# A decoder's second layer: two attention passes per batch woven into one block, with row maxima found in a pass of their own

## Chip, cores and metric

One core of one Trainium2 chip. The metric is device time of the whole program in microseconds (us), the median over several runs. The profile is one more execution of the same program, recorded by the hardware profiler.

## What is computed

A decoder of two layers on x of 4 batches x 512 rows x 512, with a context `ctx_512` of 4 x 512 x 128, all float32. The first layer (a recurrence over rows, an attention to the context, a two-expert FFN) and the FFN of the second layer (32 experts of which each row takes four, and a shared one) are the same before and after. The second layer's two attentions, cut to what matters:

```python
def _L1_attn_ref(x, w_qkv, w_out, ln_scale, ln_bias):       # 16 heads of 32
    q, k, v = jnp.split(x @ w_qkv, 3, axis=-1)
    ...
    q = layernorm(apply_rope(q, cos, sin), ln_scale, ln_bias)   # over each head's 32
    k = layernorm(apply_rope(k, cos, sin), ln_scale, ln_bias)
    a = jnp.tril(jnp.einsum('bhnd,bhmd->bhnm', q, k) ** 4)
    denom = jnp.sum(a, axis=-1, keepdims=True)
    out = jnp.einsum('bhnm,bhmd->bhnd', a / denom, v)
    return out.transpose(0, 2, 1, 3).reshape(b, n, e) @ w_out

def _L1_xattn_ref(q, k, v, q_norm_w, k_norm_w, w_out):      # 16 query heads, 4 key/value heads
    q = rope(_rms_norm(q, q_norm_w))
    k = rope(_rms_norm(k, k_norm_w))
    scores = jnp.einsum('bgnqd,bgkd->bgnqk', qg, k) / sqrt(32)
    attn = softmax(jnp.where(causal, scores, -1e30))
    out = jnp.einsum('bgnqk,bgkd->bgnqd', attn, v)
    return out... @ w_out.T

x = _layernorm(x + _L1_attn_ref(x, ...), axis=-1)
x = _layernorm(x + _L1_xattn_ref(x, ctx_512, ctx_512, ...), axis=-1)
```

## The kernel before

Each engine runs its own instruction stream: TensorE multiplies into PSUM (`ps`, eight banks of 512 float32 columns on 128 partitions), VectorE, ScalarE and GpSimd work between PSUM and SBUF, and SyncE issues the transfers. Semaphores tell one engine that another is done; a stream stands at its first wait that isn't met, and nothing behind it on that engine can pass.

The **first layer** is one block. Its passes are generators that yield a planned time ahead of each piece of work; `weave` merges such generators, on each engine, in the order of these times. Only the order counts: the times are no delays. So batch b+1's recurrence runs between the matmuls of batch b's FFN. The last stage ends at about 948 us, and the experts of the second layer's FFN begin behind 2077 us with their first transfer.

The **second layer** (`second_layer`) is written otherwise. First a block loads `w_qkv`, `w_oatt`, `w_oxatt` and small constants (L1486 to L1489) and the turned rows `x3T` of batch 0; every engine waits for all. Then a loop over the four batches runs two blocks a turn, `polynomial_pass` and `softmax_pass`, each with a barrier at its end, and the semaphores cleared in between.

`polynomial_pass` projects (L801: for each of four row tiles j, queries, keys and values, 12 matmuls of 128 x 512), turns query and key rows about (rope on VectorE, add and centring on GpSimd, L926; the normalising multiply on VectorE), transposes them into `qT` and `kT`, and then goes through 32 steps: two heads by one key block. A score is key-major, two heads in two row tiles of 32 (L862), into banks 0 to 3 in turns; ScalarE squares it (L915), GpSimd cuts the causal triangle, VectorE squares again, and the products with the values and with ones go, two column tiles of 32 at a time, into banks 4 to 7, as TensorE's order is score n, product n-2. Then `attended` divides, `project_attended` multiplies by `w_oatt` (L105), the residual is added and the rows are normalised (`norm_rows`), and transposed into `x_rowsT`.

`softmax_pass` normalises those rows and the context, turns them, transposes both, and goes through 32 steps: two heads by one *query* tile. A score is row-major (L1069), the causal bias is added by a matmul of `causal_b` with the identity (L1072), VectorE takes the row maximum (L1237), ScalarE takes the exponential with it as a bias (L1167) into `pr`, and since a product needs keys on the partitions, TensorE turns each 128 x 128 tile of probabilities back (L1084, 160 a batch), ScalarE and VectorE copy them out of PSUM into `pT` (L1174, L1244), and the products (L1099) put numerators and denominators of a pair into four column tiles. It divides by a reciprocal made with ScalarE (L1181) and by VectorE, multiplies by `w_oxatt`, adds the residual (L1266), normalises, transposes, and stores `x5T` (L1279); the next batch's `x_inT` is loaded at L1272.

## Time and profile before

| | |
|---|---|
| median of 3 runs | 2966.58 us (2966.18 to 2972.49) |
| the profiled execution | 2965.11 us, its span 2963.6 us |
| TensorE (PE) busy | 2571.5 us, 87% of the span |
| VectorE (DVE), ScalarE (ACT), GpSimd (POOL) busy | 45%, 24%, 26% |
| granted TensorE clock, mean | 0.90 of 2.4 GHz |
| first layer | 0 to about 948 us |
| the four batches of the second layer | start near 971, 1240, 1517 and 1799 us; last store at 2070 us |

The span is what the profiler recorded of the program; the time of the execution is 1.5 us longer. PEld is TensorE's weight load, which runs beside the multiply. "Clock" is what share of full speed TensorE was granted. A line with "<-" reads output, arrow, inputs, by the program's buffer names; `x32` counts instructions, a float32 matmul being two.

### The profile page before, as it was taken

How to read it: one execution, taken by the hardware profiler on the slowest of the kernel's cores; microseconds unless marked ns; L12 is line 12 of the kernel's file. 1: busy time of each engine (PE TensorE's matmuls, PEld its weight loads, DVE VectorE, ACT ScalarE, POOL GpSimd, SP SyncE). 2: the span in 40 equal slices, each digit the busy share in tenths (PEclk: the TensorE clock that was granted, in tenths of full speed). 3: DMA queues.
4: the chain of work that ended last, by engine and by line, in shares of the span. 5: the costliest groups of instructions: out<-in, count | busy, mean ns of one | idle time of the engine just before them, and what ended most of it. 6: DMA issues, size and time to landing. Idle time of an engine off the chain costs nothing. (4 is left out here: it accounts for less than half of the span.)

```text
span 2963.6 us, 31911 instructions
## 1 busy us (share of the span) xinstructions
PE 2571.5 (87%) x9777; PEld 1198.3 (40%) x9778; DVE 1341.9 (45%) x2107; ACT 723.8 (24%) x1503; POOL 758.1 (26%) x789
## 2 busy tenths in 40 slices
PE   4569989999996798887989797978899899999987
PEld 1133443443443334433433343334344355555533
DVE  3747539529501366446544654554220122222237
ACT  1021130220211235333523342344100011111122
POOL 4617228038010211032012102210062022222245
PEclk7579989989998897998899798979899999999998
DMA  6401042041032100100010001000541156656446
GB/s 230 143 0 54 22 128 75 0 148 37 0 114 96 43 1 15 47 1 15 1 47 0 15 1 47 1 15 23 208 160 67 51 175 200 226 183 193 147 123 193
DMA packets 133701, 240.32 MB, mean 81 GB/s; under 512 B 11969, under 2 KB 64321, under 8 KB 133601
## 3 DMA queue, kind: packets, MB, share of 16 engines
q1 hardware_dynamic: 108000, 155.01, 16.0%
q0 software_dynamic: 25600, 83.91, 8.5%
q8 instruction: 71, 1.16, 0.2%
q14 instruction: 30, 0.24, 0.0%
HBM read 224.99 MB, written 88.21 MB: 106 GB/s over the span
## 5 line engine op out<-in xcount | busy, mean ns | idle before, releaser
L449 POOL TENSOR_TENSOR u<-xpT,dbc 128x512 f32<-128x512 f32 x224 | 291.6, 1331 | 87.2 <-DMA dbc<-delta_rows 63.0
L492 DVE TENSOR_TENSOR_SCAN h<-ps,u 128x512 f32<-128x512 f32 x256 | 290.9, 1196 | 36.3 <-POOL u L449 36.3
L1963 PE MATMUL ps_expert<-w_gu,rowsT 128*128 x768 | 268.1, 493 | 5.9 <-DMA w_dn<-in_w_dn 5.9
L801 PE MATMUL ps<-w_qkv,x_inT 128*128 128x512 f32 x384 | 183.7, 637 | 53.6 <-PEq L1482 27.4
L1983 PE MATMUL ps_expert<-w_dn,hT_exp 96*128 x384 | 180.8, 593 | 0.6 <-DVE hT_exp L2022 0.6
L923 POOL TENSOR_TENSOR sq<-sq,r_rows 128x1024 f32<-128x1024 f32 x16 | 37.6, 2348 | 551.0 <-DVE r_rows L950 551.0
L1963 PEld LDWEIGHTS ps_expert<-w_gu,rowsT 128*128 128x128 f32 x768 | 139.6, 192 | 85.0 <-issue 8.8
L985 DVE TENSOR_TENSOR sq<-sq 128x1024 f32<-128x1024 f32 (+3 forms) x128 | 105.6, 835 | 135.8 <-POOL sq L932 135.8
L332 PE MATMUL ps<-h,ones_at 128*32 128x512 f32 x512 | 82.1, 719 | 86.1 <-DVE h L492 86.1
L1237 DVE TENSOR_REDUCE nmx<-ps 128x2 f32<-128x256 f32 (+3 forms) x128 | 105.5, 824 | 110.7 <-PE ps L1072 109.4
L1167 ACT ACTIVATE pr<-ps,nmx 128x128 f32<-128x128 f32 (+3 forms) x256 | 120.7, 522 | 125.8 <-DVE nmx L1237 125.8
L2059 POOL DMA_DIRECT2D expert_out<-y_exp x96 | 52.3, 545 | 351.7 <-ACT y_exp L2037 345.3
L801 PEld LDWEIGHTS ps<-w_qkv,x_inT 128*128 128x128 f32 x384 | 77.8, 207 | 146.4 <-issue 146.4
L915 ACT ACTIVATE sq<-ps 128x1024 f32<-128x1024 f32 (+3 forms) x128 | 89.6, 703 | 164.6 <-PE ps L862 164.4
L637 PE MATMUL ps<-xT,w_1a 128*128 128x512 f32 x256 | 126.9, 629 | 0.6 <-ACT hT L685 0.6
L1084 PE MATMUL ps<-ident,pr 128*128 128x128 f32 x640 | 114.6, 304 | 14.2 <-ACT pT L1174 8.5
L1069 PE MATMUL ps<-x_rowsT,qT 32*128 32x384 f32 (+3 forms) x512 | 124.3, 567 | 2.7 <-ACT qT L1150 2.7
L2017 DVE TENSOR_TENSOR h_exp<-silu,ps_expert 128x192 f32<-128x192 f32 x96 | 34.0, 354 | 204.1 <-ACT silu L2043 204.1
L932 POOL TENSOR_SCALAR_AFFINE_SELECT sq<-sq 128x256 f32<-128x256 f32 x128 | 59.6, 467 | 249.4 <-ACT sq L915 249.4
L652 PE MATMUL ps<-w_0b,hT 128*128 128x512 f32 x256 | 122.3, 610 | 0.0
L637 PE MATMUL ps<-xT,w_0a 128*128 128x512 f32 x256 | 120.2, 600 | 0.0
L652 PE MATMUL ps<-w_1b,hT 128*128 128x512 f32 x256 | 116.5, 602 | 0.0
(268 smaller groups left out, 4162.6 us busy)
## 6 DMA issues: line engine op xcount, KB each, us to landing
w_gu<-in_w_gu SPq DMA_DIRECT2D x96, 768.0 KB
w_dn<-in_w_dn SPq DMA_DIRECT2D x96, 384.0 KB
expert_rows<-zeros SPq DMA_DIRECT2D x4, 6144.0 KB, 26.3
rows<-expert_rows POOLq DMA_DIRECT2D x96, 256.0 KB, 3.2
expert_out<-y_exp POOLq DMA_DIRECT2D x96, 256.0 KB, 2.3
dbc<-delta_rows SPq DMA_DIRECT2D x64, 256.0 KB, 3.2
x_inT<-x3T SPq DMA_DIRECT2D x5, 1024.0 KB, 5.3
x_inT<-in_xT SPq DMA_DIRECT2D x4, 1024.0 KB, 7.4
```

What stands on the lines that cost most here:

```text
L449: nc.gpsimd.tensor_tensor(A.u[:, i % RING, :], A.xpT[:, c, :], A.dbc[:, s % DRING, :], ALU.mult).then_inc(sem["product"], 1)
L492: nc.vector.tensor_tensor_scan(A.h[:, i % HRING, :], decay_ps[:, c, s:s + 1].to_broadcast([P, S]), A.u[:, i % RING, :], 0.0, ALU.mult, ALU ...
L637: last = nc.tensor.matmul(st.ps[:, 4 + f % 2, :], up[:, k, f * P:(f + 1) * P], XT[:, k, :], start=(k == 0), stop=(k == KC - 1))
L652: last = nc.tensor.matmul(st.ps[:, 6 + j % 2, :], F.hT[:, f, j * P:(j + 1) * P], down[:, f, :], start=(f == 0), stop=(f == NF - 1))
L801: last = nc.tensor.matmul(st.ps[:, bank, :], st.xT_in[:, k, j * P:(j + 1) * P], st.w_qkv[:, k, n * E:(n + 1) * E], start=(k == 0), stop=(k ...
L985: nc.vector.tensor_tensor(part, part, part, ALU.mult).then_inc(sem["weighed"], 1)
L1069: nc.tensor.matmul(st.ps[:, bank + q, 0:w], qT[part, g, j * P:(j + 1) * P], kT[part, g, 0:w], start=True, stop=False, tile_position=(hh * ...
L1084: last = nc.tensor.transpose(st.ps[:, TURN_BANK + q, at * P:(at + 1) * P], pr[:, n % 2, q, i * P:(i + 1) * P], st.ident[:, :])
L1167: nc.scalar.activation(pr[:, n % 2, q, 0:w], st.ps[:, 2 * (n % 2) + q, 0:w], ACT.Exp, bias=nmx[:, n % 4, q:q + 1]).then_inc(sem["exped"], 1)
L1237: nc.vector.tensor_reduce(nmx[:, n % 4, :], st.ps[:, 2 * (n % 2):2 * (n % 2) + 2, 0:w], AX_X, ALU.max, negate=True).then_inc(sem["max_read ...
L1963: last = nc.tensor.matmul(ps[:, 2 + p, 0:2 * INNER], rowsT[:, p, k, :], w_gu[:, bass.ds(at, 1), k, :].rearrange("p a n -> p (a n)"), start ...
L1983: last = nc.tensor.matmul(ps[:, 6 + p, :], hT[:, p, c, :], w_dn[0:HALF_IN, bass.ds(at, 1), c, :].rearrange("p a n -> p (a n)"), start=(c = ...
```

## The change

Both passes become generators with a plan (`PolyPlan`, `SoftPlan`), one per engine, and the whole second layer is one block in which `weave` merges them: polynomial batch b has the plan of period b, softmax batch b that of period b+1. No barrier stands between batches. The polynomial pass keeps PSUM banks 0 to 3, the softmax pass 4 to 7.

Polynomial: a macro-step m is four heads by one key block, scored as two pairs into banks 0 and 1; the products of four heads fill four column tiles of bank 2 (values) and of bank 3 (ones). The division takes Ln and Exp on ScalarE in place of a reciprocal. The normalising multiply moves from VectorE to GpSimd.

Softmax: heads are padded from 32 to 64 columns. A first pass scores row-major and keeps only the negated row maxima (`most`); these are transposed, copied to `mostT` and written by two DMAs into row 32 of each head's queries in `qT`, where the keys hold a 1. A second, key-major score over 64 rows then has the maximum subtracted; ScalarE takes the exponential, GpSimd cuts the triangle, and the product reads it directly. The 160 transposes of probabilities and their copies are gone.

Weights: `w_oatt`, `w_oxatt` and `w_qkv` and the first `x3T` are loaded during the first layer into buffers that have become free there; seven small constants remain at the block's start. The row buffers of a batch are double. New lines of the diff, cut to its core (M is the plan of the pass):

```diff
+                def following():
+                    base = PERIOD * (NB - 1)
+                    yield base + MixPlan.row(0)
+                    sp.wait_ge(mixed["xp_psum"], mix_nth("xp_psum", NB - 1, KC))
+                    sp.dma_start(st.w_oatt[:, :, :], weights(T["w_oatt"])).then_inc(st.loaded["next"], 16)
+                    sp.dma_start(st.xT_in[:, :, :], T["x3T"][0].rearrange("(k p) t -> p k t", p=P)
+                                 ).then_inc(st.loaded["next"], 16)
+                    sp.wait_ge(mixed["out_psum"], mix_nth("out_psum", NB - 1, NT))
+                    sp.dma_start(st.w_oxatt[:, :, :], weights(T["w_oxatt"])).then_inc(st.loaded["next"], 16)
+                    yield base + PERIOD
+                    sp.wait_ge(mixed["x_ready"], mix_nth("x_ready", NB - 1, 2 * NT))
+                    sp.dma_start(st.w_qkv[:, :, :], weights(T["w_qkv"])).then_inc(st.loaded["next"], 16)
                 weave(joined(mix_sync(nc, st, mixed, sp, T, b) for b in range(NB)),
...
+SECOND_PERIOD = 175.0
...
+class PolyPlan:
+
+    rows = staticmethod(lambda j: 16.5 * j)
+    step = staticmethod(lambda m: 74.5 + 4.3 * m)
+    early = 144.5
+    out = 150.0
+    final = staticmethod(lambda j: 158.0 + 2 * j)
...
+    def project_rows_of(j, n, time):
+        for k in range(KC):
+            yield base + time + 0.86 * k
+            if k == 0 and n == 0:
+                if j:
+                    pe.wait_ge(sem["qk_rotated"], nth("qk_rotated", b, 3 * j))
+                else:
+                    pe.wait_ge(sem["xT_loaded"], nth("xT_loaded", b, 16))
+                    if b:
+                        pe.wait_ge(sem["row_ready"], nth("row_ready", b - 1, NT))
+            if k == 0 and n == 2 and j:
+                pe.wait_ge(sem["v_ready"], nth("v_ready", b, j))
+            last = nc.tensor.matmul(st.ps[:, n, :], st.xT_in[:, k, j * P:(j + 1) * P],
+                                    st.w_qkv[:, k, n * E:(n + 1) * E], start=(k == 0), stop=(k == KC - 1))
+        last.then_inc(sem[("q_rows", "qk_rows", "v_rows")[n]], 1)
...
+    def score(m, pair):
+        g, i = m // NT, m % NT
+        n = 2 * m + pair
+        if n == 0:
+            pe.wait_ge(sem["qk_rotated"], nth("qk_rotated", b, 3 * NT))
+            pe.wait_ge(sem["q_kept"], nth("q_kept", b, NT))
+            pe.wait_ge(sem["k_kept"], nth("k_kept", b, NT))
+        else:
+            pe.wait_ge(sem["squared"], nth("squared", b, n))
+        for q in range(2):
+            part = slice((2 * pair + q) * HD, (2 * pair + q + 1) * HD)
+            last = nc.tensor.matmul(st.ps[:, q, 0:S - i * P], A.kT[part, g, i * P:(i + 1) * P], A.qT[part, g, i * P:S],
+                                    start=True, stop=True, tile_position=((2 * pair + q) * HD, 0))
+        last.then_inc(sem["qk_psum"], 1)
...
+    def weigh(m, bank):
+        g, i = m // NT, m % NT
+        w = S - i * P
+        pe.wait_ge(sem["weighed"], nth("weighed", b, m + 1))
+        if i == 0 and g:
+            pe.wait_ge(sem["o_ready"], nth("o_ready", b, g))
+        for hh in range(HG):
+            head = g * HG + hh
+            weights = A.v[:, i, head * HD:(head + 1) * HD] if bank == 2 else st.ones[:, 0:HD]
+            last = nc.tensor.matmul(st.ps[hh * HD:(hh + 1) * HD, bank, i * P:S], weights,
+                                    A.sq[:, m % 2, hh, 0:w], start=(i == 0), stop=(i == NT - 1),
+                                    tile_position=(0, hh * HD))
+        if bank == 3:
+            last.then_inc(sem["pv_done"], 1)
...
+    for m in range(MACRO):
+        yield base + M.step(m)
+        score(m, 0)
+        yield base + M.step(m) + 2.15
+        score(m, 1)
+        for bank in (2, 3):
+            if m:
+                yield base + M.step(m) + 3.2 + 0.8 * (bank - 2)
+                weigh(m - 1, bank)
...
+    def square(m, pair):
+        w = S - m % NT * P
+        act.wait_ge(sem["qk_psum"], nth("qk_psum", b, 2 * m + pair + 1))
+        if m >= 2:
+            act.wait_ge(sem["pv_done"], nth("pv_done", b, m - 1))
+        nc.scalar.activation(A.sq[:, m % 2, 2 * pair:2 * pair + 2, 0:w], st.ps[:, 0:2, 0:w], ACT.Square
+                             ).then_inc(sem["squared"], 1)
+
+    def invert(g):
+        act.wait_ge(sem["pv_done"], nth("pv_done", b, NT * (g + 1)))
+        nc.scalar.activation(A.rden[:, :], st.ps[:, 3, :], ACT.Ln).then_inc(sem["den_log"], 1)
+        act.wait_ge(sem["den_log"], nth("den_log", b, g + 1))
+        nc.scalar.activation(A.rden[:, :], A.rden[:, :], ACT.Exp, scale=-1.0).then_inc(sem["den_ready"], 1)
...
+        yield base + M.rows(j) + 20.7
+        pool.wait_ge(sem["qk_rstd"], nth("qk_rstd", b, 2 * j + 2))
+        nc.gpsimd.tensor_tensor(by_head(rest, NH2), by_head(rest, NH2),
+                                A.hrstd[:, :].unsqueeze(2).to_broadcast([P, NH2, HD]), ALU.mult
+                                ).then_inc(sem["qk_normed"], 1)
...
+class SoftPlan:
+
+    head = staticmethod(lambda j: 5.0 * j)
+    most = staticmethod(lambda n: 23.0 + 1.5 * n)
+    turn = 73.0
+    place = 75.0
+    step = staticmethod(lambda n: 78.0 + 2.15 * n)
+    out = staticmethod(lambda j, k: 151.5 + 2.4 * j + 0.86 * k if k < KC - 1 else 159.0 + 0.4 * j)
+    final = staticmethod(lambda j: 162.5 + 2 * j)
...
+    def score(n):
+        pair, j = n // NT, n % NT
+        w, bank = (j + 1) * P, 4 + 2 * (n % 2)
+        if n == 0:
+            pe.wait_ge(sem["k_kept"], nth("k_kept", b, NT))
+            pe.wait_ge(sem["q_kept"], nth("q_kept", b, NT))
+        if n >= 2:
+            pe.wait_ge(sem["max_ready"], nth("max_ready", b, n - 1))
+        for q in range(2):
+            part = slice(q * PAD, q * PAD + HD)
+            nc.tensor.matmul(st.ps[:, bank + q, 0:w], A.qT[part, pair, j * P:(j + 1) * P], A.kT[part, pair // 2, 0:w],
+                             start=True, stop=False, tile_position=(q * PAD, 0))
+        for q in range(2):
+            last = nc.tensor.matmul(st.ps[:, bank + q, j * P:w], st.ident_b[:, :], st.causal_b[:, :],
+                                    start=False, stop=True)
+        last.then_inc(sem["s_psum"], 1)
...
+    yield base + M.turn
+    pe.wait_ge(sem["max_ready"], nth("max_ready", b, NSTEP))
+    for j in range(NT):
+        last = nc.tensor.transpose(st.ps[:, 4, j * P:(j + 1) * P], A.most[:, j, :], st.ident[:, :])
+    last.then_inc(sem["max_psum"], 1)
...
+    def keyed_score(n):
+        pair, i = n // NT, n % NT
+        if n == 0:
+            pe.wait_ge(sem["max_kept"], nth("max_kept", b, 1))
+            pe.wait_ge(sem["max_placed"], nth("max_placed", b, 32))
+        else:
+            pe.wait_ge(sem["exped"], nth("exped", b, n))
+        for q in range(2):
+            part = slice(q * PAD, (q + 1) * PAD)
+            last = nc.tensor.matmul(st.ps[:, 4 + q, 0:S - i * P], A.kT[part, pair // 2, i * P:(i + 1) * P],
+                                    A.qT[part, pair, i * P:S], start=True, stop=True, tile_position=(q * PAD, 0))
+        last.then_inc(sem["qk_psum"], 1)
...
+    def weigh(n):
+        pair, i = n // NT, n % NT
+        g, w = pair // 2, S - i * P
+        pe.wait_ge(sem["masked"], nth("masked", b, n + 1))
+        if i == 0 and pair >= 2:
+            pe.wait_ge(sem["o_ready"], nth("o_ready", b, pair - 1))
+        for what in range(2):
+            weights = ctx[:, i, g * HD:(g + 1) * HD] if what == 0 else st.ones[:, 0:HD]
+            for q in range(2):
+                at = ((2 * (pair % 2) + q) * HD + what * P // 2) % P
+                last = nc.tensor.matmul(st.ps[at:at + HD, 6 + pair % 2, i * P:S], weights, A.eT[:, n % ERING, q, 0:w],
+                                        start=(i == 0), stop=(i == NT - 1), tile_position=(0, at))
+        last.then_inc(sem["eT_used"], 1)
...
+    for n in range(NSTEP + 2):
+        if n < NSTEP:
+            yield base + M.step(n)
+            keyed_score(n)
+        if n >= 2:
+            yield base + M.step(n) + 0.6
+            weigh(n - 2)
...
+    def exp(n):
+        w = S - n % NT * P
+        act.wait_ge(sem["qk_psum"], nth("qk_psum", b, n + 1))
+        if n >= ERING:
+            act.wait_ge(sem["eT_used"], nth("eT_used", b, n - ERING + 1))
+        nc.scalar.activation(A.eT[:, n % ERING, :, 0:w], st.ps[:, 4:6, 0:w], ACT.Exp).then_inc(sem["exped"], 1)
...
+        nc.vector.tensor_reduce(A.most[:, j, pair:pair + PAD + 1:PAD], st.ps[:, bank:bank + 2, 0:w], AX_X, ALU.max,
+                                negate=True).then_inc(sem["max_ready"], 1)
...
+        diag = A.eT[:, n % ERING, :, 0:P]
+        nc.gpsimd.affine_select(out=diag, in_=diag, compare_op=ALU.is_ge, fill=0.0, base=0,
+                                pattern=[[0, 2], [1, P]], channel_multiplier=-1).then_inc(sem["masked"], 1)
...
+    yield base + SoftPlan.place
+    sp.wait_ge(sem["max_kept"], nth("max_kept", b, 1))
+    for q in range(2):
+        sp.dma_start(A.qT[q * PAD + HD:q * PAD + HD + 1, :, :], A.mostT[q * PAD:q * PAD + PAIRS, :]
+                     ).then_inc(sem["max_placed"], 16)
...
+                sp.sem_inc(poly["xT_loaded"], 16)
+                weave(joined(poly_sync(nc, st, poly, sp, T, b) for b in range(NB)),
+                      joined(soft_sync(nc, st, soft, sp, T, b) for b in range(NB)))
+                sp.wait_ge(st.stored, 32 * NB)
+
+            @block.tensor
+            def _(pe):
+                weave(joined(poly_tensor(nc, st, poly, pe, b) for b in range(NB)),
+                      joined(soft_tensor(nc, st, soft, pe, b) for b in range(NB)))
```

## Rows read from the trace of the kernel before

**Rows 1.** Windows by stage: length, busy (instructions) of each engine, clock, DMA share, GB/s.

```profile
970.00:1026.00 56.00, 49.61 (x128) 22.78 (x128) 24.59 (x28) 15.15 (x25) 19.57 (x8) 0.92 0.08 24
1026.00:1091.00 65.00, 63.06 (x384) 22.02 (x384) 39.56 (x56) 22.59 (x33) 14.90 (x32) 0.97 0.00 1
1091.00:1110.00 19.00, 14.20 (x38) 6.01 (x32) 12.72 (x24) 2.15 (x9) 0.00 (x0) 0.95 0.00 0
1110.00:1131.00 21.00, 8.66 (x32) 5.87 (x32) 15.20 (x32) 13.13 (x37) 8.53 (x8) 0.50 0.17 51
1131.00:1214.00 83.00, 78.22 (x609) 40.54 (x610) 44.64 (x70) 44.97 (x104) 0.00 (x0) 0.91 0.01 1
1214.00:1247.00 33.00, 22.44 (x58) 10.74 (x58) 9.38 (x18) 6.52 (x15) 0.00 (x0) 0.79 0.29 104
...
970.00:2078.00 1108.00, 945.73 (x4928) 429.23 (x4928) 584.30 (x912) 413.05 (x873) 172.17 (x193) 0.87 0.05 17
```

**Rows 2.** Timeline of SyncE's queue, 1938 to 2072: start, duration, line, instruction.

```profile
1941.15 0.38 SPq L1272 DMA_DIRECT2D x_inT<-x3T  x1
...
2070.47 0.38 SPq L1279 DMA_DIRECT2D x5T<-x_rowsT  x1
```

**Rows 3.** Timeline of the softmax pass's tail, 1213 to 1230.

```profile
1213.73 14.00 PE L105 MATMUL ps<-w_oxatt,qT 128*128 128x512 f32 x32
...
1213.86 0.60 ACT L1181 ACTIVATE rden<-ps 128x512 f32<-128x512 f32 x1 [2.56 <-PE ps L1099]
...
1226.91 0.69 DVE L1266 TENSOR_TENSOR r_rows<-x_rows,ps 128x512 f32<-128x512 f32 x1 [1.37 <-PE ps L105]
...
1228.89 0.68 DVE L1266 TENSOR_TENSOR r_rows<-x_rows,ps 128x512 f32<-128x512 f32 x1
```

**Rows 4.** Timeline of TensorE in the softmax loop, 1150 to 1157.

```profile
1150.59 0.49 PE L1069 MATMUL ps<-x_rowsT,qT 32*128 32x128 f32 x4
1151.01 0.29 PE L1072 MATMUL ps<-causal_b,ident_b 128*128 128x128 bf16 x2
1151.14 1.04 PE L1084 MATMUL ps<-ident,pr 128*128 128x128 f32 x8
1152.11 0.70 PE L1069 MATMUL ps<-x_rowsT,qT 32*128 32x256 f32 x4
...
1155.28 1.13 PE L1069 MATMUL ps<-x_rowsT,qT 32*128 32x512 f32 x4
1156.34 0.29 PE L1072 MATMUL ps<-causal_b,ident_b 128*128 128x128 bf16 x2
```

**Rows 5.** Timeline of TensorE, the products of a softmax pair, 1147 to 1150.

```profile
1147.50 0.62 PE L1099 MATMUL ps<-pT,ctx_rows 128*32 128x512 f32 x2
...
1149.79 0.33 PE L1084 MATMUL ps<-ident,pr 128*128 128x128 f32 x1
```

**Rows 6.** Timeline of TensorE in the first layer, 300.5 to 302.

```profile
300.89 1.07 PE L332 MATMUL ps<-h,ones_at 128*32 128x512 f32 x8 [1.10 <-DVE h L492]
```

**Rows 7.** Timeline of TensorE in the polynomial loop, 1035 to 1044.

```profile
1035.32 1.13 PE L862 MATMUL ps<-qT,kT 32*128 32x512 f32 x4
...
1043.07 1.13 PE L862 MATMUL ps<-qT,kT 32*128 32x512 f32 x4
```

**Rows 8.** DMA issues: count, KB each, median us from issue to landing.

```profile
delta_rows<-delta SPq DMA_DIRECT2D x4, 32.0 KB, 2.4
```

**Rows 9.** Groups by shape, 970 to 1026: busy, mean ns; idle before.

```profile
L926 POOL TENSOR_TENSOR r_rows<-sq,hmean 128x1024 f32<-128x1024 f32 x4 | 10.2, 2544 | 6.5 <-DVE hmean L958 6.5
```

**Rows 10.** Groups by shape in the polynomial loop, 1026 to 1091.

```profile
L915 ACT ACTIVATE sq<-ps 128x1024 f32<-128x1024 f32 x8 | 8.2, 1023 | 15.9 <-PE ps L862 15.9
...
L915 ACT ACTIVATE sq<-ps 128x256 f32<-128x256 f32 x8 | 3.1, 383 | 15.7 <-PE ps L862 15.7
```

**Rows 11.** Timeline of SyncE's queue ahead of the second layer, 943 to 971.

```profile
948.92 0.38 SPq L1486 DMA_DIRECT2D x_inT<-x3T  x1
...
951.55 7.02 SPq L1489 DMA_DIRECT2D head_ln<-in_head_ln  x1
```

More of the change, by code:

```diff
@@ L38 @@
     pass
-def run_pass(nc, body):
-    with nc.Block() as block:
-        body(block)
 def load_log_exp(nc):
@@ L1311, in first_layer @@
         experts = signals(nc, ctx, [n for n in FFN_COUNT], "ffn_")
-        st.loaded = signals(nc, ctx, "first small out sim ffn zeroed rows_stored".split(), "loaded_")
+        st.loaded = signals(nc, ctx, "first small out sim ffn zeroed rows_stored next".split(), "loaded_")
         st.made = signals(nc, ctx, "filled a_exp a_more decay bias_apart".split(), "made_")
@@ L1358, in first_layer @@
         st.a_exp = sb("a_exp", [P, KC, STATE])
-        st.x = [sb(f"x_{n}", [P, NT, E]) for n in range(2)]
         st.xT = [sb(f"xT_{n}", [P, KC, S]) for n in range(2)]
@@ new lines, in soft_gpsimd @@
+def soft_gpsimd(nc, st, sem, pool, b):
+    base, nth, A, M = SECOND_PERIOD * (b + 1), soft_nth, st.soft, SoftPlan
+    for j in range(NT):
+        p = j % 2
+        yield base + M.head(j) + 2.5
+        pool.wait_ge(sem["k_turned"], nth("k_turned", b, 3 * j + 3))
+        nc.gpsimd.tensor_tensor(A.kn[p], A.kt1[p], A.kt2[p], ALU.add).then_inc(sem["k_rope"], 1)
+        yield base + M.head(j) + 3.5
+        pool.wait_ge(sem["q_turned"], nth("q_turned", b, 3 * j + 3))
+        if j >= 2:
+            pool.wait_ge(sem["q_psum"], nth("q_psum", b, j - 1))
+        nc.gpsimd.tensor_tensor(A.qr[p][:, :, 0:HD], by_head(A.t1[p], HEADS), by_head(A.t2[p], HEADS), ALU.add
+                                ).then_inc(sem["q_rope"], 1)
+    for n in range(NSTEP):
+        yield base + M.step(n) + 1.8
+        pool.wait_ge(sem["exped"], nth("exped", b, n + 1))
+        diag = A.eT[:, n % ERING, :, 0:P]
+        nc.gpsimd.affine_select(out=diag, in_=diag, compare_op=ALU.is_ge, fill=0.0, base=0,
+                                pattern=[[0, 2], [1, P]], channel_multiplier=-1).then_inc(sem["masked"], 1)
@@ L1484, in _ @@
             def _(sp):
[L1485 to L1487 removed]
                 for t, src in loads:
[L1489 to L1490 removed]
+                    sp.dma_start(t, src).then_inc(more["consts_loaded"], 16)
@@ new lines, in _ @@
+            @block.gpsimd
+            def _(pool):
+                for p in range(2):
+                    nc.gpsimd.memset(B.krep[p][:, :, :, HD:PAD], 0.0).then_inc(more["gaps"], 1)
+                    nc.gpsimd.memset(B.qr[p][:, :, HD:PAD], 0.0).then_inc(more["gaps"], 1)
+                pool.wait_ge(more["gaps"], 4)
+                for p in range(2):
+                    nc.gpsimd.memset(B.krep[p][:, :, :, HD:HD + 1], 1.0).then_inc(more["gaps"], 1)
+                nc.gpsimd.memset(B.most[:, :, :], 0.0).then_inc(more["gaps"], 1)
+                weave(joined(poly_gpsimd(nc, st, poly, pool, b) for b in range(NB)),
+                      joined(soft_gpsimd(nc, st, soft, pool, b) for b in range(NB)))
@@ L1506, in second_layer, with _ @@
+            @block.vector
+            def _(dve):
+                dve.wait_ge(more["consts_loaded"], 16 * len(loads))
+                weave(joined(poly_vector(nc, st, poly, dve, b) for b in range(NB)),
+                      joined(soft_vector(nc, st, soft, dve, b) for b in range(NB)))
         with nc.Block() as block:
@@ L1508, in _ @@
             def _(sp):
-                sp.wait_ge(sem["rows_stored"], 32 + 32 * NB)
-        with nc.Block() as block:
-            @block.sync
-            def _(sp):
-                sp.sem_clear(lasting)
+                nums = sorted(h.num for h in everything)
+                assert nums == list(range(nums[0], nums[0] + len(nums))), nums
+                sp.sem_clear(range(nums[0], nums[-1] + 1))
 def layers(nc, T):
@@ L1528, in layers @@
         st.eps = sb("eps", [P, 2])
+        st.x = [sb(f"x_{n}", [P, NT, E]) for n in range(2)]
+        st.large = sb("large", [P, HRING + RING, S])
+        st.w_qkv = st.large.rearrange("p a d -> p (a d)").rearrange("p (k n) -> p k n", k=KC)
+        st.w_oatt, st.w_oxatt = st.w_in, st.w_o
         first_layer(nc, st, T)
```

980 lines of the change are left out of this document (432 added, 548 removed).

## The prediction

> **What bounds the kernel now.** I read the windows by stage first, then the order of instructions on TensorE inside a stage, then mean durations by shape, then DMA. The change touches the second layer alone, which runs from 970 us to the last store of x5T at 2070.5 us [rows 1, 2]. It is four batches, each a polynomial pass and a softmax pass, with a barrier after each. The reader is to see in the windows that the stages of one batch have different limits. In the projections (970 to 1026) and both attention loops (1026 to 1091, 1131 to 1214) TensorE is busy 50 of 56, 63 of 65 and 78 of 83 us; in the softmax head (1110 to 1131) it is busy 9 of 21 us, and the clock granted there is 0.50, that is 1.2 GHz. Over the whole layer the clock is 0.87 [rows 1]. So a batch costs some 277 us, of which the heads and tails hardly use TensorE, and the loops are a TensorE queue with small gaps.
>
> What TensorE can do at 2.4 GHz comes from starts, not from busy time. A 512-column matmul is two instructions; 32 of them take 14.0 us, 0.86 us a matmul [rows 3]. A score of two heads in two row tiles takes from its start to the next start 0.42 us at 128 columns and 1.06 at 512, mean 0.74; by columns alone the latter would be 0.86, so about 0.2 is lost around each score. The masking pair costs 0.13, a transpose 0.12 (eight in 0.97) [rows 4]. The value and denominator products of a softmax pair, four column tiles side by side, take 2.29 us for four key blocks, 0.57 a block [rows 5]; the four tiles run for the price of one. Four column tiles also share a bank in the first layer: eight instructions in 1.07 us with their tail [rows 6]. The polynomial loop pays these products twice over, since it uses two column tiles at a time: four of its steps take 7.75 us [rows 7].
>
> **The change part by part.** First, batch b's polynomial attention is woven with batch b-1's softmax attention: five stretches, polynomial alone, three woven, softmax alone. I sum TensorE's work in a woven one and then add where it must wait.
>
> (a) Projections and row maxima: 48 matmuls of 0.86 are 41.3; 32 + 48 transposes of 0.12 are 9.6 (the queries' heads are padded, 16 more than now); 32 first-pass scores of 0.74 + 0.13, and 0.1 to change back to the projections, are 31. Sum 82 us.
>
> (b) Attention: 32 polynomial and 32 key-major scores of 0.74 are 47.4. The 160 transposes of probabilities and their two copies out of PSUM go; the key-major scores stand in their place, and that is no gain on TensorE (32 x 0.74 = 23.7 against 160 x 0.12 = 19.2). Softmax products stay 32 x 0.57 = 18.3. Polynomial products fall to 32 x 0.57 = 18.3, since four heads now go at once. More entries into products: about 3. Sum 87 us.
>
> (c) Two output projections, 32 x 0.86 = 27.5, and 20 transposes: 30 us. So TensorE needs 199 us a woven period at full clock, which is the floor.
>
> Waits on top. The softmax norm ends each period: its four rows stand about 2 us apart on VectorE [rows 3], the transposes of x wait for them, and the next batch's projections stand behind those in TensorE's queue: 9.5 us. The softmax head takes 21 us now [rows 1]; with a rotation and a mean of the other stream between its rows (4 us) and wider copies (2) it is 27, while 20 projections and 48 transposes give TensorE 23: 4 us. The maxima are turned, copied (0.6, as the row of L1181 in [rows 3]) and placed by two DMAs; the nearest DMA row lands in 2.4 us [rows 8], against two scores as cover, so 3 us (nothing, if the polynomial scores last longer; 8, if the DMAs take three times as long). The key-major score stands behind this wait, and the polynomial stream behind it. At each change of head group ScalarE does Ln and Exp (0.6 each [rows 3]) between two squarings; the divide follows, and the products wait for it: 3 times 1 us. Filling the loop: 2. The sum is 199 + 21.5 = 220.5, and 3 for clock lost in the tail gives **224 us a period**. VectorE and ScalarE are no limit: together both passes keep VectorE busy 146 and ScalarE 104 of 277 us now by adding the windows of one batch, and copies go [rows 1].
>
> Alone, the first polynomial part takes 140 us now (56 + 65 + 19). GpSimd gets the normalising multiply; its like takes 2.54 us [rows 9] and only one row is in flight: +6. The loop has one bank a head and no longer two, so a macro-step is two times (score 0.74, squaring 0.70 [rows 10], 0.1) and part of the products, 3.5 us; 16 of them and three inversions are 60: -5. That is 141. The last softmax part takes 129.3 us now, from the load of x_inT to the x5T store [rows 2]. The first pass (31), placing (5) and 32 key-major steps of 1.55 with seven inversions (57) stand against 83: +10; head +2, projections partly done early -5: 136.
>
> Second, weights come during the first layer. Today the block's first load is issued at 948.9 [rows 11] and TensorE at 970. Seven small constants are still issued before TensorE may start, one of 7.02 us [rows 11], together about 12: 961, 9 us earlier. Their landing is hidden by the first projections; if not, it costs up to those 9 us. Loads into w_in, w_o and the old scan buffers happen while the first layer's last expert stage runs; I cost them at nothing, up to 10 us if SyncE's queue were held.
>
> Sum: 961 + 141 + 3 x 224 + 136 = 1910 against 2070.5, a gain of 160 us. The profiled execution took 2965.1 us (span 2963.6), so 2805; the median of the runs, 2966.6, is 1.5 above, which changes nothing: **2805 us**.
>
> A rule against this weaving: in today's rows a score costs 0.2 us over its columns at full clock, and I charge that for scores and about 0.1 elsewhere. The Trainium skill (TensorEngine Tiling (Array Packing), Key Properties) says that changing the tiling mode, not just the tile, drains TensorE; the woven loop changes between 32-row, 64-row and 32-column tiles eight times a macro-step, more often than either loop now. What that would make is the third rival below.
>
> **The rivals.** *It packs to the floor.* The waits fall where the other stream has work, and the clock stays at 2.4 GHz: 199 + 2 a period, 2805 - 69 = 2736 us. For it: no other engine is near its limit. Against it: the queue is fixed, and the softmax tail has nothing else in front of it.
>
> *The hand-offs show.* Each score bank pair is single now, so the next score of a stream waits for ScalarE (0.70 and 0.1). If half of 64 such waits isn't covered, 26 us a period are added: 250, 2883 us. For it: TensorE, ScalarE, GpSimd and VectorE each take both streams in one order. Against it: the other stream's score and product, 1.3 us, lie between.
>
> *The changes of tiling cost more.* If each change costs the 0.2 of today's score and not 0.1, 8 x 16 + 64 changes add 19 us: 243, 2862 us. For it: the 0.2 itself; against it: the four tiles of a product already cost no more than one.
>
> *Slower.* TensorE's clock: as long as its work is done at 1.2 GHz it takes double. The break-even is 277 us a period, 53 us of work at 1.2 GHz. The place is tail and head, where TensorE waits; today 0.87 means a quarter of the layer's time at 1.2 GHz [rows 1]. If the low clock reached 75 us of work from the tail into the maxima, the time would be 2805 + 3 x 75 = 3030 us. Against it: the wait of 10 us is half of today's head, and projections follow at once.
>
> *No effect* would need exactly that break-even.
>
> **How the numbers follow.** 0.55 for the forecast (own range 2765 to 2845, periods of 211 to 237), 0.16 for the floor, 0.13 for hand-offs, 0.10 for tiling, 0.05 slower, 0.01 no effect. A measurement here can tell about 0.2% from no change (6 us). Faster 0.94, same 0.01, slower 0.05. From 2730 to 2885 the range takes in the floor, tiling and hand-offs; what is outside is slower, and parts of the floor and hand-offs cases.
>
> **What would show it.** Loads of x_inT some 224 us apart; TensorE over 0.9 busy in the loop, with a macro-step of about 5.4 us; the polynomial products as four column tiles starting together; a gap of about 10 us on TensorE at the end of each period, with transposes waiting for VectorE; a clock over 0.93 in the layer; TensorE starting near 961. The prediction is wrong if products in one bank don't run side by side, if the maxima's DMA holds TensorE over 8 us, or if SyncE's order delays the first layer.

## The result, and the profile after

The median fell from 2966.38 to 2888.99 us (four runs each, 2886.3 to 2892.4 after). The ratio is 0.9735, 95% interval 0.9718 to 0.9752: 77 us faster, where 160 were forecast, and 4 us above the upper end of the forecast's whole range (2730 to 2885). The profiled execution took 2886.3 us, its span is 2884.5.

Windows of the changed kernel; columns as in [rows 1]: the whole second layer, the lone first polynomial loop, one woven period, the end of its first pass, its loop, the lone last softmax part, and the first pass in that part.

```profile
946.00:1990.00 1044.00, 923.94 (x4880) 371.27 (x4880) 436.16 (x592) 372.30 (x679) 243.96 (x272) 0.86 0.05 16
1009.80:1096.50 86.70, 70.48 (x385) 22.82 (x386) 25.95 (x19) 26.49 (x40) 10.15 (x16) 0.62 0.00 1
1354.60:1593.30 238.70, 221.28 (x1226) 89.51 (x1224) 110.12 (x149) 92.48 (x169) 63.02 (x69) 0.91 0.06 20
1440.00:1466.00 26.00, 23.12 (x78) 7.96 (x82) 8.32 (x8) 9.10 (x13) 5.22 (x6) 0.54 0.04 12
1466.00:1548.00 82.00, 79.51 (x709) 28.25 (x702) 26.71 (x24) 49.24 (x78) 26.12 (x43) 1.00 0.01 1
1823.00:1990.00 167.00, 133.20 (x676) 53.55 (x676) 52.43 (x88) 49.05 (x95) 21.44 (x40) 0.72 0.04 13
1847.20:1902.00 54.80, 52.95 (x188) 20.07 (x190) 24.13 (x31) 0.00 (x0) 0.00 (x0) 0.50 0.00 1
```

The column to look at is the granted clock, the third from the end. In the layer it is 0.86 and has not risen from the 0.87 of [rows 1], though TensorE now is busy 924 of 1044 us. The woven loop runs at 1.00. What runs at 1.2 GHz is the lone polynomial loop in good part, the end of the woven first pass, and the last first pass from end to end.

SyncE's queue in the changed kernel: constants (answering [rows 11]), the load of x at the start and at the first boundary, and the stores of x5T (answering [rows 2]).

```profile
944.63 0.43 SPq L1556 DMA_DIRECT2D head_ln<-in_head_ln  x1
...
946.60 0.38 SPq L1158 DMA_DIRECT2D x<-x  x1
...
1110.93 0.37 SPq L1158 DMA_DIRECT2D x<-x  x1
...
1349.50 0.36 SPq L1494 DMA_DIRECT2D x5T<-soft_kT  x1
...
1587.76 0.36 SPq L1494 DMA_DIRECT2D x5T<-soft_kT  x1
...
1822.51 0.37 SPq L1494 DMA_DIRECT2D x5T<-soft_kT  x1
...
1988.89 0.37 SPq L1494 DMA_DIRECT2D x5T<-soft_kT  x1
```

From these, in us:

| | forecast | measured | error |
|---|---|---|---|
| start | 961 | 947 | -14 |
| lone polynomial part | 141 | 164 | +23 |
| three woven periods (1110.9 to 1822.5, 237 each) | 672 | 712 | +40 |
| lone softmax part | 136 | 166 | +30 |
| last store of x5T | 1910 | 1989 | +79 |

The end of a woven first pass in the changed kernel, TensorE's timeline:

```profile
1438.70 0.49 PE L1241 MATMUL ps<-soft_kT,soft_qT 32*128 32x128 f32 x4
1439.12 0.28 PE L1244 MATMUL ps<-causal_b,ident_b 128*128 128x128 bf16 x2
1440.09 0.70 PE L1241 MATMUL ps<-soft_kT,soft_qT 32*128 32x256 f32 x4 [0.68 <-DVE most L1458]
...
1442.41 2.08 PE L1241 MATMUL ps<-soft_kT,soft_qT 32*128 32x512 f32 x4
1444.42 0.39 PE L1244 MATMUL ps<-causal_b,ident_b 128*128 128x128 bf16 x2
1445.52 1.11 PE L915 MATMUL ps<-ident,other 128*128 128x128 f32 x4 [0.70 <-POOL other L1085]
...
1452.77 2.07 PE L953 MATMUL ps<-poly_qT,poly_kT 32*128 32x512 f32 x4 [1.11 <-ACT sq L1046]
```

A score of 512 columns takes 2.08 here and 1.13 in [rows 4]; the waits around it are 0.7 to 1.1 us. The projections have run out, and only row-tiled scores, with their small bf16 masks, are left ahead of it.

### The profile page after: what moved, and what is told of

The parts are those of the page before. It is cut to its first block and busy times, and to the rows that moved or that the text cites. A ratio compares the mean times of both kernels' runs of the same rounds, so it can differ in the third digit from the quotient of the medians.

```text
span 2884.5 us, 30761 instructions
## 1 busy us (share of the span) xinstructions
PE 2544.0 (88%) x9729; PEld 1133.5 (39%) x9730; DVE 1193.7 (41%) x1787; ACT 682.2 (24%) x1307; POOL 831.8 (29%) x876
## 5 line engine op out<-in xcount | busy, mean ns | idle before, releaser
L383 POOL TENSOR_TENSOR large<-xpT,dbc 128x512 f32<-128x512 f32 x224 | 291.6, 1330 | 87.3 <-DMA dbc<-delta_rows 63.0
L426 DVE TENSOR_TENSOR_SCAN large<-ps,large 128x512 f32<-128x512 f32 x256 | 291.0, 1199 | 36.4 <-POOL large L383 36.4
L906 PE MATMUL ps<-large,x_inT 128*128 128x512 f32 x384 | 196.1, 638 | 10.9 <-SPq L1557 10.0
L1137 DVE TENSOR_TENSOR sq<-sq 128x2048 f32<-128x2048 f32 (+1 forms) x64 | 95.5, 1492 | 247.2 <-POOL sq L1092 247.2
L1458 DVE TENSOR_REDUCE most<-ps 128x2 f32<-128x256 f32 (+3 forms) x128 | 103.5, 824 | 126.4 <-PE ps L1244 126.1
L953 PE MATMUL ps<-poly_qT,poly_kT 32*128 32x128 f32 (+3 forms) x512 | 126.6, 576 | 19.8 <-ACT sq L1046 18.4
L1241 PE MATMUL ps<-soft_kT,soft_qT 32*128 32x384 f32 (+3 forms) x512 | 128.7, 585 | 7.6 <-DVE most L1458 6.1
L1266 PE MATMUL ps<-soft_qT,soft_kT 64*128 64x256 f32 (+3 forms) x512 | 112.6, 518 | 14.0 <-ACT eT L1376 10.3
L1376 ACT ACTIVATE eT<-ps 128x1024 f32<-128x1024 f32 (+3 forms) x128 | 89.8, 701 | 88.5 <-PE ps L1266 88.3
L1633 PE MATMUL ps_dispatch<-x5T_most,ws_gate 128*128 (+1 forms) x192 | 88.9, 607 | 18.2 <-DMA ws_up<-in_ws_up 18.2
```

The source lines that it names most:

```text
L383: nc.gpsimd.tensor_tensor(A.u[:, i % RING, :], A.xpT[:, c, :], A.dbc[:, s % DRING, :], ALU.mult).then_inc(sem["product"], 1)
L426: nc.vector.tensor_tensor_scan(A.h[:, i % HRING, :], decay_ps[:, c, s:s + 1].to_broadcast([P, S]), A.u[:, i % RING, :], 0.0, ALU.mult, ALU ...
L906: last = nc.tensor.matmul(st.ps[:, n, :], st.xT_in[:, k, j * P:(j + 1) * P], st.w_qkv[:, k, n * E:(n + 1) * E], start=(k == 0), stop=(k == ...
L953: last = nc.tensor.matmul(st.ps[:, q, 0:S - i * P], A.kT[part, g, i * P:(i + 1) * P], A.qT[part, g, i * P:S], start=True, stop=True, tile_ ...
L1137: nc.vector.tensor_tensor(part, part, part, ALU.mult).then_inc(sem["weighed"], 1)
L1241: nc.tensor.matmul(st.ps[:, bank + q, 0:w], A.qT[part, pair, j * P:(j + 1) * P], A.kT[part, pair // 2, 0:w], start=True, stop=False, tile_ ...
```

## The experiments

Two theories stood at first. *Clock*: TensorE's work and waits are as forecast, but part of it runs at 1.2 GHz. *Hand-offs*: a score waits for ScalarE or VectorE at any clock, since the scores in the loops have one bank a head (only the first pass takes two in turns). Ratios are to the kernel before, as for the change (0.9735); three rounds each, so intervals are about 0.002 to 0.004 to either side.

**Is it the weaving that pays?** Softmax b stands behind polynomial b on every engine (comments in the cuts are added; `...` marks what is left out):

```diff
-    base = SECOND_PERIOD * (b + 1)   # softmax; polynomial: SECOND_PERIOD * b
+    base = SECOND_PERIOD * (2 * b + 1)   # polynomial: SECOND_PERIOD * 2 * b
```

> Edit: only the order. The softmax part of batch b stands behind the polynomial part of batch b on every engine, ahead of the polynomial part of batch b+1: one block, the same instructions, nothing side by side. Weaving theory: each batch costs what the parts cost alone, 164 + 166 us, so four cost 1320 and not 1043: about 3165 us. Rival, that the one block and the key-major scores bring the gain and weaving little: about 2890 to 2950.

Measured 3173.86, ratio 1.067 (1.064 to 1.070). Stores of x5T are 331 us apart, at a clock of 0.74 (one batch of this run):

```profile
1617.80:1948.80 331.00, 266.71 (x1221) 105.38 (x1220) 107.10 (x148) 93.15 (x169) 56.34 (x68) 0.74 0.04 14
```

The key-major form in one block, unwoven, is slower than the kernel before; weaving is worth some 280 us. About half of that goes with the lower clock: against the woven period shown above, the batch takes 92 us more (331 against 239), and in 45 of them TensorE is busy longer on as many instructions (267 against 221 us, 1221 and 1226); the rest is waiting.

**Do four column tiles go for one?** Only the products' order:

```diff
-        for hh in range(HG):
-            head = g * HG + hh
...
+        for bank in (2, 3):
+            for hh in (2 * (pair - 2), 2 * (pair - 2) + 1):
+                head = g * HG + hh
```

> Edit: only the order of the polynomial products: two heads' values and ones, then the other two heads', so that two column tiles and not four stand next to each other. If four tiles run for the price of one and TensorE sets the loop, products cost twice as much: 18 us a batch, 73 in all, about 2960. If the loop waits elsewhere for that long, 0 to 20 us.

Measured 2935.77, ratio 0.987 (0.985 to 0.990): 41 us (0.0138 of 2970). Four instructions (two heads) take as long here as eight in the change, 0.84 for 384 columns. This run, then the change:

```profile
1517.11 0.84 PE L967 MATMUL ps<-sq,v 128*32 128x384 f32 x4
1517.78 0.81 PE L967 MATMUL ps<-sq,ones 128*32 128x384 f32 x4
```

```profile
1469.21 0.85 PE L966 MATMUL ps<-sq,v 128*32 128x384 f32 x8
```

The step holds. The loss is 41 us and not 73; that waits in the loop covered the rest is likely, and was not tried by itself.

**The last first pass.** Idle 128-row matmuls (the identity with a slice of w_qkv, into a free bank) behind its scores and in the head, then narrower ones, then ones of 32 rows:

```diff
         score(n)
+        if b == NB - 1:
+            warm(nc, st, 0, 1)         # 128x256 columns; e6: 128; e9: 32 rows, 128 columns
```

> Edit: in the last batch's softmax part, which has no polynomial stream beside it, each row-maximum score is followed by one idle 128x128x256 float32 matmul into a free bank, and each of the four turned rows of the head by six; the results are not used. Clock theory: the first pass there (55 us for 32 scores) is slow because TensorE is granted 1.2 GHz in it; the idle work keeps it at 2.4, a score with its mask takes 0.87 and the idle matmul 0.43 us, so 32 take some 42 us, and the turn and placing behind it some 7 us less: 20 us faster, about 2869 us, clock in the pass near 1.0. Hand-off theory: the scores wait for the row maxima and for single banks; then the added 56 matmuls stand in the queue and it is 10 to 30 us slower, 2900 to 2920.

> Edit: as the first run, but the idle matmul behind each score of the last batch's first pass is 128 columns wide and not 256 (0.21 us and not 0.43). Clock theory: if that is enough to keep 2.4 GHz, the pass falls from 42 to some 36 us: 6 us faster than the first run, 20 faster than the change, about 2868. If it is not enough the pass is back at 55 us or more and the time at 2885 to 2895.

> Edit: as the sixth run (2875 us), but the idle matmul behind each score of the last batch's first pass uses 32 of the 128 rows (32x128, as a score does) for the same 128 columns. The wide idle work of the head stays. If the low clock in that pass comes from TensorE standing still between scores, this idle work fills the same gaps: clock 1.0 in the pass and 2875 us. If it goes with the kind of work (scores in row tiles, whose rows are few), the clock stays at 0.5 there and the pass takes 55 us and more: 2890 to 2900.

Measured 2879.46 (0.9685), 2875.02 (0.9673, 0.9657 to 0.9689) and 2900.56 (0.9765). The gains over the change, some 10 to 15 and 14 to 18 us, are below the 20 expected. First the pass in e6, then in e9 the ten us ahead of it and the pass:

```profile
1851.00:1893.00 42.00, 40.24 (x258) 21.54 (x256) 25.66 (x32) 0.00 (x0) 0.00 (x0) 1.00 0.00 1
```

```profile
1844.40:1854.40 10.00, 10.00 (x65) 6.94 (x65) 2.61 (x4) 1.62 (x2) 1.03 (x1) 1.00 0.00 0
1854.40:1914.00 59.60, 59.00 (x222) 29.22 (x222) 23.73 (x29) 0.00 (x0) 0.00 (x0) 0.50 0.00 1
```

In e9 TensorE was busy in all of the ten us ahead of the fall and in 59.0 of the 59.6 behind it, and the granted clock was 0.50. So idle time does not explain this fall. Hand-offs don't either: with work added, e1 and e6 are faster.

The next run adds nothing. A head's score is contracted over its padded 64 rows:

```diff
-            part = slice(q * PAD, q * PAD + HD)
+            part = slice(q * PAD, (q + 1) * PAD)
```

> Edit: only the first pass's scores: each head is contracted over its whole padded width of 64 rows and not over 32; the added rows are zero in the queries then. No instruction is added, columns are as before. Theory that the low clock goes with the rows that the scores occupy: the clock is up in the first pass, alone (55 us become some 30, 25 faster) and at the end of each woven one (10 a period): 2835 to 2850. Theory that the idle work helped in another way (more instructions, wider gaps between scores): clock 0.5 in the pass as before, 2885 to 2895.

Measured 2865.06, ratio 0.9639 (0.9623 to 0.9655). The last first pass, and the lone softmax part:

```profile
1848.40:1885.00 36.60, 29.75 (x182) 12.55 (x180) 24.66 (x30) 0.60 (x1) 0.00 (x0) 1.00 0.00 0
1819.60:1968.00 148.40, 112.25 (x676) 47.58 (x676) 52.44 (x88) 49.52 (x98) 21.43 (x40) 0.86 0.04 14
```

With fewer busy us (29.75 of 36.6) TensorE is granted 2.4 GHz, though it is at 0.50 in the head just before (1844 to 1848); the part falls from 166 to 148. In this pass it is the rows that the scores occupy, shown with columns and instructions unchanged. The size was overstated: the stretch at the end of the woven passes stayed low (a clock of 0.63 over 28 us), so the woven periods gave 0 to 3 us each (236.1 for the one shown above) and not 10. There the clock falls at about 1442, in a wait of 2.2 us for the polynomial's last rows, and is 0.50 through the 32-row and 64-row scores behind it; the edit, which widens first-pass scores alone, does not reach those.

**The lone polynomial loop.** Idle work behind both scores; behind one, half as wide; two banks in turns; products between the scores:

```diff
         score(m, 0)
+        if b == 0:
+            warm(nc, st, 7, 1, 512)    # e2, also behind score(m, 1); e5: 256, here only
...
+        first = 4 * pair if b == 0 else 0      # e10: first bank of this pair's score
...
+        if b == 0 and m:                       # e17: instead of behind score(m, 1)
+            weigh(m - 1, 2)
+            weigh(m - 1, 3)
```

> Edit: in the first batch's polynomial part, which runs alone, each of the 32 scores is followed by one idle 128x128x512 float32 matmul into a bank of the softmax pass, and twelve of half the width stand ahead of the last row's transposes; the results are not used. Clock theory: the loop (86 us where 60 was forecast) runs at 1.2 GHz; the idle work fills the wait for the squaring and keeps 2.4 GHz: 86 falls to some 65, 20 us faster, about 2869. Hand-off theory: the score waits for the squaring of its one bank at either clock; the loop keeps its length or the 27 us of idle work come on top: 2889 to 2915.

> Edit: as the second run, but with only one idle matmul of half the width (128x128x256, 0.43 us) a macro-step, behind its first score, where TensorE waits for the squaring. In the second run the clock was back at 2.4 GHz from 1028 us on, and 32 idle matmuls of 0.86 stood in the loop, which ate what the clock gave. Clock theory: 16 macro-steps of 3.5 and three inversions, some 62 us in place of 86: 20 us faster than the change, about 2868. Hand-off theory: the score waits for the squaring at either clock: the loop keeps 80 us or more, 2885 to 2895.

> Edit: in the first batch's polynomial part alone, the second pair of heads is scored into two banks of the softmax pass, so that a score no longer waits for the squaring of the one before it. Nothing is added. Hand-off theory: the 0.5 to 1.1 us of idle TensorE ahead of each of 32 scores go, and with them the low clock: 86 us become some 56, 30 us faster, about 2860. Clock theory: idle time goes (some 12 us), but what is left is still scores and products at 1.2 GHz, 74 us: 12 us faster, about 2877.

> Edit: in the first batch's polynomial part, the products of the macro-step before stand between the two scores of a macro-step and not behind them, so that they cover the wait for the squaring. Nothing is added or removed. Hand-off theory: the 16 us of idle TensorE in that loop go and the clock rises: 87 us become some 60 to 65, 22 us or more faster than the change: ratio 0.966. Clock theory with hand-offs minor: idle time goes but the scores and products stay at 1.2 GHz in good part: 10 to 15 us, ratio 0.969. If the products then wait for VectorE's square instead: within 5 us of the change, ratio 0.972 to 0.975.

Measured 2890.33 (0.973), 2884.98 (0.970), 2868.25 (0.966, 0.962 to 0.970) and 2923.67 (0.983). In e2 the loop kept its length, but 32 idle matmuls went through it, 28 of them (24 us) in this window:

```profile
1028.60:1097.50 68.90, 68.70 (x421) 23.21 (x414) 22.06 (x18) 22.32 (x35) 8.88 (x14) 1.00 0.00 1
```

The other work in these 69 us is about 45, for 14 macro-steps 3.2 each at full clock; since the idle work also fills the waits, this alone doesn't tell how long the loop would be without it. e2 gains nothing since its idle work ate what the clock gave. e5 gave 8 us in its trace, at a clock of 0.77 in the loop, and 4 to 10 in its time; that lies where hand-offs were to put it, but the clock, which the edit was to hold up, was not up.

What the clock costs in this loop can be read in the change itself, where the same three macro-steps run once at either level:

```profile
1042.31:1052.66 10.35, 7.50 (x76) 3.00 (x72) 1.92 (x2) 4.01 (x6) 1.27 (x2) 0.98 0.01 2
1060.76:1076.83 16.07, 13.66 (x76) 4.81 (x72) 1.92 (x2) 4.01 (x6) 1.27 (x2) 0.50 0.00 1
```

One group of four macro-steps wholly at 1.2 GHz takes 24.2 us (1060.76 to 1084.93). If all of it shrinks as this part does, it takes 15.6, and four groups 62: an estimate from these rows, beside 60 forecast and 86 measured (1009.84 to 1095.72). By it the clock is nearly all that lengthened the loop. The idle time in these 86 us, 16, is about what the forecast left for waits (60 less some 42 of scores and products).

e10 gained 20 us, but not by the waits. Its loop, then that of the change:

```profile
1024.67 0.71 PE L954 MATMUL ps<-poly_qT,poly_kT 32*128 32x256 f32 x8
...
1028.52 0.64 PE L967 MATMUL ps<-sq,v 128*32 128x256 f32 x8 [1.28 <-DVE sq L1139]
```

```profile
1042.31 0.70 PE L953 MATMUL ps<-poly_qT,poly_kT 32*128 32x256 f32 x4
1043.71 0.70 PE L953 MATMUL ps<-poly_qT,poly_kT 32*128 32x256 f32 x4 [0.70 <-ACT sq L1046]
```

Two pairs in banks of their own run side by side in four row tiles: eight instructions in 0.71 us where four take 0.70. The loop takes 63 us in place of 86, at a clock of 0.78 and not 0.62. TensorE is idle as long as before (17 us, and 16), now for VectorE's square and division more than for ScalarE. e17 was to separate side by side from waits and did not: the products, moved ahead, stand waiting for VectorE (24 us in the loop, beside 14 for ScalarE still), and the loop grew to 115. It does show that a wait in that loop is not free.

**The woven periods.** Idle work at the end of the first pass, then other plans for the softmax stream:

```diff
+        if n >= 24 and b + 1 < NB:             # e7
+            warm(nc, st, bank, 1)
...
-    most = staticmethod(lambda n: 23.0 + 1.5 * n)
-    turn = 73.0
-    place = 75.0
-    step = staticmethod(lambda n: 78.0 + 2.15 * n)
+    most = staticmethod(lambda n: 21.0 + 1.25 * n)     # e8, e11; e18: 22 + 1.38 n
+    turn = 62.5                                        # e18: 66.5
+    place = 64.5                                       # e18: 68
+    step = staticmethod(lambda n: 69.0 + 2.15 * n)     # e11: 73; e18: 74
```

> Edit: in the three woven periods, one idle matmul (128x128x256) ahead of each of the last eight row-maximum scores, in the bank that the score then overwrites, and four of 512 columns behind the turning of the maxima. Clock theory: 24 us at 1.2 GHz at the end of each first pass become full speed, 11 us back less 6 of idle work: 5 a period, 15 in all, about 2874. Theory that the waits for the last row's rope and norm and for the placing set this stretch: they take as long at any clock, and the idle work adds 0 to 10 us: 2889 to 2900.

> Edit: only numbers of the softmax plan: the first pass from 21 in steps of 1.25 (was 23, 1.5), turn 62.5 (73), placing 64.5 (75), key-major steps from 69 (78), output projection from 142.5 (151.5), final rows from 153.5 (162.5). So the maxima are placed while the polynomial's last rows are still turned, and the softmax norm and its transposes lie beside the polynomial's last products and output. Theory that the miss lies where both streams wait at once (end of first pass, tail), with the clock falling there: 24 us at 1.2 GHz and 7 us of idle tail shrink by half, 10 to 15 us a period, about 2850. If the low clock only moves with the first pass, which has the same scores: within 6 us of the change.

> Edit: the shifted softmax plan of the eighth run (2876 us), where the tail's 7 us of idle TensorE had gone but 5.4 us of a new wait for the placing stood ahead of the polynomial's last rows; the key-major steps now begin at 73 (69 there, 78 in the change), output from 146.5, final rows from 157. If the placing wait is then covered: 5 us a period, 15 in all, about 2861. If the clock or the tail takes it back: 2870 to 2880.

Measured 2883.72 (0.9704), 2875.69 (0.9677) and 2879.41 (0.9694). In e7 the clock of the stretch rises from 0.54 to 0.87, and the period's from 0.91 to 0.96, but the period only falls from 238.7 to 236: idle work of 6.9 us took most of it.

```profile
1354.40:1590.40 236.00, 218.24 (x1246) 90.52 (x1244) 110.23 (x149) 92.38 (x169) 64.50 (x69) 0.96 0.06 20
1438.00:1464.00 26.00, 23.31 (x105) 9.39 (x106) 9.16 (x8) 8.96 (x13) 6.70 (x6) 0.87 0.03 8
```

The plans, whose output and final rows move as well, shift the idle time and don't remove it: most of the tail's 7 us goes, and in e8 the placing is bare, in e11 the polynomial's last rows. First e8, then e11:

```profile
1457.50 1.66 PE L1266 MATMUL ps<-soft_qT,soft_kT 64*128 64x512 f32 x4 [4.00 <-DMA soft_qT<-mostT]
```

```profile
1449.82 1.11 PE L915 MATMUL ps<-ident,other 128*128 128x128 f32 x4 [7.09 <-POOL other L1085]
```

**Together.** e12 puts idle work everywhere on e11's plan; e14 joins 64 rows and two banks, e15 adds e11's plan, e16 idle work in the last head, e18 the plan between.

> Edit: the plan of the run before, and idle work at the low-clock stretches: one 128x128x512 matmul a macro-step in the first batch's polynomial part, the sixth run's in the last softmax part with five of 512 columns at its placing, and one of 128 columns ahead of row-maximum scores 14 to 31 in the woven periods. If the clock is the whole of what the forecast missed and the pieces add up (8 and 14 us in the alone parts, 6 in the woven, 14 to 28 from the plan): 2825 to 2845. If they overlap: about 2860.

> Edit: the run before and the two more banks of the first batch's polynomial part. If the two causes are separate they add: 20 us less than the run before, 2815 to 2830.

> Edit: the run before with the softmax plan of the eleventh run. There the plan gave 10 us, most of it from the tail; its 7 us of idle time ahead of the polynomial's last rows stay: 5 to 10 us less than the run before. If the plan's gain was the clock's, nothing.

> Edit: the run before with the idle work of the first run in the last batch's head (six of 128x128x256 a row). If 64 rows keep a clock that is up but do not raise one that fell in the head, the last first pass needs this: 10 to 25 us less than the run before. If they raise it by themselves: no difference.

> Edit: the fifteenth run (2817 us) with a plan between its own and that of the change: first pass from 22 in steps of 1.38, turn 66.5, placing 68, key-major steps from 74, output from 147.5, final rows from 158. If first-pass scores fill the 7 us of idle TensorE ahead of the polynomial's last rows: 3 to 6 us a period, 2800 to 2810. If the maxima then come too late and the placing wait is bare: 2817 to 2830.

Measured 2847.22 (0.958), 2839.71 (0.9557), 2817.40 (0.9484, 0.9464 to 0.9503), 2817.48 (0.9484) and 2832.51 (0.9528). The causes add (0.9639 and 0.9557 differ by 24 us), and e15 beats both kernels without any idle work: 152 us below the one before of the same chip, some 72 below the change. The plan gave 22 in it, where it had given 10 to 12 on the change. Its last head needs no idle work, and the plan between fails: it brings the wait at the tail back (4.1 us ahead of a transpose), and stretches at 1.2 GHz. The lone parts and two woven periods of e15:

```profile
949.00:1091.00 142.00, 111.25 (x544) 44.47 (x544) 52.16 (x56) 43.34 (x73) 35.90 (x28) 0.85 0.07 20
...
1324.00:1550.00 226.00, 207.62 (x1222) 86.81 (x1223) 111.61 (x149) 92.46 (x170) 60.10 (x69) 0.96 0.06 21
1550.00:1776.00 226.00, 208.45 (x1206) 85.02 (x1204) 105.99 (x139) 89.03 (x156) 58.36 (x66) 0.92 0.02 7
1776.00:1921.00 145.00, 108.12 (x676) 45.42 (x676) 52.45 (x88) 49.64 (x98) 21.43 (x40) 0.90 0.05 18
```

## Where the forecast was right and where it failed

**TensorE's work: right.** In the woven period from 1354.6, TensorE is busy 221 us, 38 of them in stretches granted 0.51 to 0.53 (1366 to 1373, 1414 to 1421, 1441 to 1465, 1581 to 1588); at full clock that is 202 (199 forecast). Four column tiles side by side and no bound by VectorE or ScalarE: both hold (110 and 92 of 239 us).

**Waits: right in sum.** Idle time of TensorE in that period is 17 us (21.5 forecast); 6.8 of it stand at the tail. The placing costs 4.0 us where nothing covers it (e8); I had taken 3 with two scores as cover. The loop's macro-step takes 5.75 us (22.99 for four, 1476.94 to 1499.93), 5.4 forecast. So the rival that hand-offs cost 26 us a woven period did not come (its premise, that every score's banks are single now, holds for the loops and not for the first pass). Nor did the one of tiling changes. The Trainium skill (TensorEngine Tiling (Array Packing), Key Properties) says that a change of tiling mode drains TensorE. The 202 us leave no room for 19 more: what the changes cost lies within what I charged.

**The clock: wrong, and this is the step that failed.** I put "3 for clock lost in the tail" into a period; it lost 19 (half of the 38), about 2 of them in the tail (1581 to 1588). The lone parts I worked out at today's pace or at full clock, with no term for the clock: the first pass in the last part was 31 and took 55 at 0.50, the lone loop was 60 and took 87 at 0.62. By these rows the clock cost about 48 us more than allowed for in the three periods, some 25 in the loop and 18 in the last pass (at full clock it takes 37 in e13; the other 6 are waits for VectorE that the 31 left out): near 91, of which the earlier start and shorter waits in the periods, together some 27, hid a part. That the error is 79 and no more is to that extent luck. The "slower" rival had the mechanism, but in the wrong place: in tail and head, where TensorE waits. The tail and head do fall to 1.2 GHz, yet it costs little there (some 5 of the 19 us, 1366 to 1373 and 1581 to 1588), as TensorE has little to do. It costs where TensorE is busy, in scores of two heads in row tiles: in the first pass with only a bf16 mask between them, in the lone loop with products that take half the time they took. The kernel before mixes them otherwise: its softmax loop alternates them with transposes and products [rows 4, 5], and its polynomial loop has two column tiles at a time. I read its 0.91 and 0.97 [rows 1] as the pace of scores; they were those of the mixture.

The Trainium skill (TensorE: Matmul & The Clock Gate, What's actually happening) says that the clock is set by how busy the PE (TensorE) has been recently. By recorded busy time the trace disagrees: 59.0 of 59.6 us busy at 1.2 GHz in e9, 29.75 of 36.6 at 2.4 in e13.

**The start: 14 us better.** The constants, head_ln among them, take 0.35 to 0.43 us each to issue and not up to 7 [rows 11]; the first projection stands behind their issue, not their landing; and the first layer ends 5.6 us earlier (its last store of x is issued at 935.4, before at 941.0). Why it does was not tried, and part of it is this one execution: in the traces of the experiments, which leave the first layer as it is, that store is issued at 936.4 to 939.8.

**What stays open.** Why the clock falls in the lone polynomial loop: products of 128 rows stand between its scores, so the rows of the scores alone don't say it, and e10 and e17 don't separate the mixture from the waits. And in e13 to e15, stretches around the placing still fall to 1.2 GHz; only the last first pass has its cause shown.

## What to carry to other kernels

When a change takes work off TensorE or puts it by itself, price what is left at the clock that *this* mixture will get, not at that of the loop it was taken from: a stretch of narrow row tiles alone can run at half clock while the profile shows it busy. Look at the granted clock for each stage before counting busy shares; where it is 0.5, wider row tiles (e13) or a little full-array work between (e6) can cost less than they seem, though too much of it takes back what the clock gives (e2). And where small scores have banks to spare, let four row tiles stand next to each other.

## What the runs showed of the hardware

- Scores of 32 rows a tile with their bf16 masks, nothing else beside them (the change): granted clock 0.50 at 53.0 busy of 54.8 us. The same scores over 64 rows (e13): 1.00 at 29.8 of 36.6.
- One idle 128-row matmul of 128 columns behind each of those 32-row scores: 1.00 (e6); one of 32 rows: 0.50 (e9).
- The same macro-steps of the lone polynomial loop: 10.35 us at a clock of 0.98, 16.07 at 0.50 (the change).
- Four row tiles in banks of their own, 256 columns: eight instructions in 0.71 us (e10), as four in 0.70. Four column tiles, 384 columns: eight in 0.85, as four of two tiles in 0.84 (e4).
